# A new order for the level steps, the passes, the issues and TensorE's turns in a fused attention and 4-bit feed-forward layer

## What was changed

The four tables are replaced. The numbers of clips, adds, scalings, passes, DMA issues, rounds and units are the same; only their places differ. In the new TensorE table a "+" joins two rounds into one turn. Before, the 40 rounds of maxima and scores made 20 turns of two; now 16 of them stand in eight such turns and 24 stand alone. Ahead of the first layer norm VectorE had 52 level steps and now has 57; between it and the end 45 (16 clips, 29 adds and scalings) and now 40 (13 and 27). ScalarE had 47 passes ahead of the layer norm's root and now has 52.

```diff
--- before.py
+++ after.py
@@ -691,35 +691,21 @@
             mm.then_inc(down_s, 1)
 
 
-ACT_TERMS = (8, 4, 5, 5, 4, 0, 0, 0, 0, 3, 4, 0, 1, 1, 0, 0, 1, 0, 0, 3, 0, 1, 0, 0, 0, 0, 3, 1, 3, 1, 12, 8, 11, 2,
-            3)
-
-DVE_PLAN = ("ccacca", "accaccaas", "c", "", "c", "", "a", "", "c", "c", "", "", "c", "", "", "c", "a", "s", "", "a",
-            "ca", "cc", "sc", "s", "aaacsasccc", "sacascc", "cas", "accasccacssaacascc", "sccaacas", "sccaacccassaa",
-            "a", "sasas")
-
-POOL_PLAN = "cscscocsccmcscmcsscmssssxsccmscccmscssmcsmscsmsss"
+ACT_TERMS = (7, 6, 6, 5, 2, 1, 0, 1, 2, 1, 0, 6, 1, 0, 2, 0, 0, 1, 0, 2, 0, 0, 0, 1, 0, 0, 2, 3, 3, 2, 14, 0, 10, 0,
+            6)
+
+DVE_PLAN = ("cccacaa", "ccaccacacc", "", "c", "a", "c", "", "", "", "", "", "", "ca", "", "", "ca", "c", "s", "cas",
+            "ca", "", "c", "c", "a", "ssccasasc", "sacascsacc", "casc", "sacaccacaacssccsaa", "casc", "ccaasscacs",
+            "", "aasaasas")
+
+POOL_PLAN = "ccccocsscmscxcmscscmcsscssmsscscmsccsmcsmcsssmsss"
 
 MERGED = tuple(range(4, 20, 2))
 
-def pair_of(kind, k):
-    return [((kind, 2 * k), (kind, 2 * k + 1))]
-
-
-def mixed(m, s):
-    return [(("m", m), ("s", s))]
-
-
-def one(*turns):
-    return [((turn[0], int(turn[1:])),) for turn in turns]
-
-
 PE_ORDER = (
-    pair_of("m", 0) + pair_of("m", 1) + one("v4") + pair_of("m", 2) + one("v5") + pair_of("m", 3) + one("v6")
-    + pair_of("m", 4) + one("v7") + pair_of("m", 5) + one("t0") + mixed(12, 0) + mixed(13, 1) + mixed(14, 2) + mixed(15, 3)
-    + one("c0") + mixed(16, 4) + mixed(17, 5) + one("c1") + mixed(18, 6) + mixed(19, 7) + one("c2", "t1") + pair_of("s", 4) + one("c3")
-    + pair_of("s", 5) + one("c4") + pair_of("s", 6) + one("c5", "n0") + pair_of("s", 7) + one("c6", "n1") + pair_of("s", 8)
-    + one("c7") + pair_of("s", 9) + one("c8", "n2", "c9"))
+    "m0+m1 m2+m3 v4 m4+m5 v5 m6 m7 m8 m9 v6 v7 m10+m11 t0 s0 s1 s2+m12 m13 s3 m14 s4 c0 m15 s5 s6 c1 m16 "
+    "m17+s7 m18 m19 c2 s8+s9 t1 c3 s10+s11 s12 s13 c4 s14 s15 c5 n0 s16 s17 n1 s18 c6 s19 c7 c8 c9 n2")
+PE_ORDER = [tuple((r[0], int(r[1:])) for r in turn.split("+")) for turn in PE_ORDER.split()]
 
 COPY_AT = (3, 6)
```

## What the kernel has to compute

```python
x = x + attention(x, Wq, Wkv, Wo) + bo;  x = layernorm(x)        # 1024 x 512
w = NF4_CODE[q.reshape(-1)]                                      # 16 levels
w = w.reshape(-1, 64) * absmax[:, None]                          # Wg, Wu: 1792 x 512, Wd: 512 x 1792
h = silu(x @ Wg.T) * (x @ Wu.T)
x = x + h @ Wd.T;  x = layernorm(x)
```

## Baseline

| | before |
|---|---|
| time, median of 3 (lowest to highest) | 164.33 us (164.19 to 164.69) |
| the profiled execution's own time | 165.16 us |
| its span, slowest core (all cores) | 163.4 us (159.1 to 163.4) |
| TensorE matmuls busy | 112.9 us (69%) |
| VectorE busy | 126.4 us (77%) |
| ScalarE busy | 110.7 us (68%) |
| GpSimd busy | 37.0 us (23%) |
| chain that ended last: ScalarE, VectorE, TensorE, DMA | 27%, 25%, 21%, 14% |

### Its profile

One profiled execution on the slowest core, in us unless ns is written; L12 is line 12 of the kernel. 1 busy time (PEld: TensorE's weight loads), 2 busy tenths in 40 slices (PEclk: granted clock), 3 DMA queues, 4 the chain that ended last, 5 costly groups with the idle time before them and its releaser, 6 DMA issues.

```text
span 163.4 us, 2206 instructions; the slowest of 8 cores (159.1 to 163.4 us)
## 1 busy us (share of the span) xinstructions
PE 112.9 (69%) x844; PEld 72.1 (44%) x844; DVE 126.4 (77%) x146; ACT 110.7 (68%) x124; POOL 37.0 (23%) x57
## 2 busy tenths in 40 slices
PE   0039996269873579657839985469997987962970
PEld 0023595036541143434324432159997977430420
DVE  3335169989999655699999954759979799999932
ACT  3635529974373522699996997979999993997000
POOL 2000835012020000042314452405333411420000
PEclk9999999957999555999995999955999999999597
DMA  5999999999742300066987509997899989485001
GB/s 138 238 326 305 317 342 308 233 331 342 179 155 104 128 6 0 0 128 213 314 187 234 219 13 215 276 261 255 151 275 303 322 180 326 84 212 222 4 0 64
DMA packets 9371, 32.30 MB, mean 198 GB/s; under 512 B 1296, under 2 KB 1552, under 8 KB 9232
## 3 DMA queue, kind: packets, MB, share of 16 engines
q0 software_dynamic: 7200, 26.22, 55.5%
q1 hardware_dynamic: 2160, 5.94, 12.1%
HBM read 27.69 MB, written 0.26 MB: 171 GB/s over the span
## 4 chain that ended last, share of the span: by engine, by line
ACT 27%; DVE 25%; PE 21%; DMA 14%; issue 7%; SPq 3%; DVEq 0%; ACTq 0%
DMA w_all<-codes 11%; ACT ring L247 9%; ACT w_all L247 8%; DVE piece_max L415 7%; PE ps L543 5%; ACT probs L318 5%; PE ps L548 5%; PE ps L689 4%; DVE w_all L379 4%; DMA ring<-ring 3%; PE ps L616 3%; DVE w_all L374 3%; DVE piece_max L417 2%; DVE ring L359 2%; DVE ring L362 2%
## 5 line engine op out<-in xcount | busy, mean ns | idle before, releaser
L247 ACT ACTIVATE ring<-ring 128x1024 f32<-128x1024 f32 x42 | 44.1, 1050 | 15.8 <-DVE ring L359 15.8
L247 ACT ACTIVATE w_all<-w_all 128x1024 f32<-128x1024 int32 (+1 forms) x42 | 44.0, 1048 | 7.1 <-DVE ring L362 7.0
L543 PE MATMUL ps<-kT,q_zero 32*128 32x512 f32 (+1 forms) x96 | 20.7, 678 | 16.3 <-DVE piece_max L415 7.8
L676 PE MATMUL ps<-x1T,w_all 128*128 128x128 f32 x224 | 28.1, 291 | 3.2 <-DVE hidT L475 2.5
L676 PEld LDWEIGHTS ps<-x1T,w_all 128*128 128x128 f32 x224 | 27.6, 206 | 4.0 <-DVE hidT L475 2.9
L374 DVE TENSOR_TENSOR w_all<-ring,w_all 128x1024 f32<-128x1024 f32 x21 | 25.5, 1217 | 3.4 <-DMA ring<-ring 3.3
L318 ACT ACTIVATE probs<-ps 128x1024 f32<-128x1024 f32 (+1 forms) x20 | 18.1, 941 | 11.0 <-PE ps L564 10.9
L379 DVE SCALAR_TENSOR_TENSOR w_all<-w_all,scales_sb 128x1024 f32<-128x1024 f32 x21 | 25.4, 1216 | 0.0
L415 DVE TENSOR_REDUCE piece_max<-ps 128x2 f32<-128x1024 f32 x16 | 19.2, 1218 | 6.8 <-PE ps L560 3.6
L217 POOL DMA_DIRECT2D scales_sb<-scales x21 | 16.8, 801 | 28.7 <-DVE w_all L379 28.7
L209 POOL DMA_DIRECT2D w_all<-codes x18 | 10.4, 587 | 49.9 <-DVE ring L362 34.4
(11 more groups left out here) (57 smaller groups left out, 97.5 us busy)
## 6 DMA issues: line engine op xcount, KB each, us to landing
scales_sb<-scales POOLq DMA_DIRECT2D x21, 512.0 KB, 6.5
w_all<-codes POOLq DMA_DIRECT2D x18, 512.0 KB, 8.0
ring<-ring POOLq DMA_DIRECT2D x8, 512.0 KB, 6.5
xT_sb<-xT SPq DMA_DIRECT2D x4, 512.0 KB, 10.5
w_all<-codes SPq DMA_DIRECT2D x3, 512.0 KB, 10.5
wq_sb<-wq SPq DMA_DIRECT2D x1, 1024.0 KB, 14.7
wo_sb<-wo POOLq DMA_DIRECT2D x1, 1024.0 KB, 17.1
wkv_sb<-wkv SPq DMA_DIRECT2D x1, 512.0 KB, 6.7
```

Source lines behind the costliest of these rows:

```text
L247: act.activation(of, source, ACT.Prelu, bias=b, scale=a, alpha=alpha).then_inc(term_d, 1)
L543: mm = pe.matmul(ps[:, bank + a, col:col + n], q_zero[rows, h, blk * P:(blk + 1) * P], kT[rows, h, k0:k0 + n], start=True, stop=k0 + n < 2 ...
L676: mm = pe.matmul(ps[:, 2 * (s % 2) + which, j * TOK:(j + 1) * TOK], w_all[:, n, c0 + j * P:c0 + (j + 1) * P], x1T[:, c, :], start=c == 0, ...
```

## Forecast, written ahead of the run

The prediction took VectorE to bound the second half, but not the middle. From 164.3 us it took 4.2 off, added 1, took 1.5 off and added about 1 of new waits: 160.6 us, range 156.5 to 165.5 us.

## Measured

The changed kernel takes 154.93 us (154.52 to 155.61, four runs) against 164.26 us of the kernel before in the same comparison. In a second comparison, beside 164.46 us of the kernel before, the same kernel took 153.02 us (150.98 to 154.26), a ratio of 0.9226 (0.9135 to 0.9317); why the two differ is said at the end. The profiled execution of the first comparison took 155.61 us; its slowest core has a span of 153.3 us, 10.1 us less than before.

What follows compares the result with a forecast made beforehand.

Steps and rivals of the forecast that it cites:

- The step that failed: Middle stage before the first layer norm: some 1.5 us back, against about 1 us on the norm's chain and 1 us of waits.
- the middle stage 1.5 us back: Middle stage: products start before both banks are read, two exponentials precede the second transposition; some 1.5 us back if TensorE keeps up.
- the layer norm's chain: Right ahead of the first layer norm: a longer run of ScalarE passes and VectorE steps adds about 1 us.
- new waits: Place not given: about 1 us of new waits added in the sum.
- single waits (2.2 us, 4.2 us): VectorE's waits in the middle: 2.2 us for a mixed turn's products, later 4.2 us for the transposed context.
- extra steps: Before the second normalisation: of three extra steps, about 3 us fit into the 4.2 us wait.
- The step that was right in mechanism and size: Three clips and two heavier steps move from behind the first layer norm to ahead: about 4.2 us off the bound stretch.
- the bound behind the layer norm: From the first layer norm to the end VectorE's level work sets the time: busy 29.1 of 30 us, 120 to 150.
- The strongest rival: Middle stage: twelve single turns at 1.2 GHz add 8 us, moved steps return 4: 168 us; chance of slower 0.20.

## Looking back

### Why the prediction was wrong, and where it was right

**The main cause.** The prediction said 160.6 us, 2.3% faster, with 156.5 us as the lower end. The change was worth 9.3 us (164.26 to 154.93), and 11.4 us when measured again (164.46 to 153.02), because TensorE's turns and the tables of the other engines were laid out for one another. Neither half gains by itself. With the three other tables new and the old turns the kernel took 167.97 us (ratio 1.0195); with the new turns and the other tables old, but for four passes moved by one exponential, 174.4 us beside 165.72 us before (the mean of its two faster executions). Were the two effects added up, +3.5 and +8.7 us, the kernel would be 12 us slower; it is 9 to 11 us faster. The profiles show it, in us on the slowest core and, in brackets, by the median over eight cores:

| kernel | to the end of the first layer norm | from there to the end |
|---|---|---|
| before | 107.0 (106.3) | 53.9 (52.4) |
| changed, first and second measurement | 102.8 (100.0), 102.3 (99.5) | 47.8 (48.1), 46.9 (46.2) |
| new level tables, old turns | 118.3 (115.7) | 46.2 (46.2) |
| new turns, old level tables | 117.8 (113.8) | 52.1 (54.2) |
| changed, five steps and passes put back | 100.3 (98.9) | 50.5 (50.5) |
| changed, ten pairs of rounds joined | 108.2 (107.6) | 46.2 (46.2) |
| before, mixed turns split | 110.7 (104.4) | 51.3 (51.5) |

**What makes them belong together.** Each engine does its list in order, and in the middle stage every list waits for another: a pass of ScalarE for a clip of VectorE, a maximum of VectorE for a turn of TensorE, a turn for the banks that exponentials and maxima free. With new turns and old tables one pass stood ahead of two ready exponentials and waited 5.12 us for its clip; TensorE then waited 4.88 us for the exponentials' banks and VectorE 4.21 us for TensorE. In the changed kernel the longest wait of VectorE in that stage is 1.33 us. The Trainium skill, PSUM — Partial Sum Buffer, section "Engine vs sequencer instructions", says that the queues of ScalarE, VectorE and GpSimd are strictly first in, first out, and that matmuls start and end in program order; by that rule a misplaced entry holds up all behind it, and the traces agree with the three waits just given.

**The step that failed: what the new order itself gives ahead of the layer norm.** The prediction gave the middle stage 1.5 us back, set about 1 us on the layer norm's chain and 1 us for new waits, so that the layer norm would end some 0.5 us later. It ended 4.2 us earlier on the slowest core and 6.4 us earlier by the median, with five more level steps ahead of it. With the five steps and passes put back, the kernel still took 155.55 us against 164.46: 8.9 us come from the new order alone, where the prediction had 0.5 us (1.5 back, 1 of new waits). By the medians 3.0 of the 6.4 us lie between the two sets of maxima (28.8 to 25.8 us) and 3.2 us from there to the second normalisation (24.3 to 21.1 us). From 56 to 72 us VectorE and ScalarE are busy 14.7 and 13.9 of 16 us, against 11.1 and 8.2. The size was taken from single waits (2.2 us, 4.2 us) instead of from the idle time of the whole stage: all that VectorE did not work in these 16 us, 4.9 us, and ScalarE's 7.8 us, was open to a better match. A smaller slip: four extra steps stand ahead of the second normalisation (53, before 49), not three.

**The step that was right in mechanism and size: five steps from behind the layer norm.** The prediction took about 4.2 us off there and set 1 us on the layer norm's chain. Behind the layer norm the kernels in which 45 steps stand there need 50.4 to 50.6 us once their waits for merging transfers are taken off (53.9 - 3.3 before; 50.5 with the steps put back; 52.1 - 1.7 with the new turns and old tables; 51.3 - 0.9 with split turns), and where 40 steps stand there and VectorE sets the end it is 46.2 us. That is 4.3 us. Ahead of the layer norm the steps cost 0.6 us by the medians (99.5 against 98.9). As a time, the move was worth some 3 us: 155.55 us with the steps put back, 153.02 us for the changed kernel in the same comparison (ratios 0.9406 and 0.9226, with intervals that don't meet).

**A term that was missing: the merging transfers.** VectorE's adds waited 3.3 us behind the layer norm for GpSimd's accumulating transfers, which stood in the profile before (3.4 us idle ahead of line 374). That is the slowest core; over the eight cores it is 0.5 to 3.3 us, with a median of 1.7. The sum left it out, and after the change no core waits there. Which table did it is open. The kernels without the wait all have the new tables of VectorE, ScalarE and GpSimd together, and those with it, the new turns (1.7 us) and the split turns (0.9 us) on the old level tables, have the three old ones. No kernel ran in which GpSimd's order alone was old or new.

**What took a part back: TensorE at a lower clock.** The prediction saw VectorE as the bound behind the layer norm to the end. In the first profile TensorE ran from 104.65 to 147.85 us without a wait, and the stretch took 47.8 us instead of 46.2 us. Behind the layer norm the account of the slowest core is then -4.3 (steps) -3.3 (merges) +1.6 (TensorE) = -6.0 us, measured -6.1. This bound is not the kernel's alone: measured again, the same kernel needed 46.2 us on seven of eight cores, as gate and up took some 3 us less. Ahead of the layer norm, the second half of the output projection took 3.78 us instead of 1.98 on the slowest core, at a granted clock of 0.50 instead of 1.00: another 1.8 us lost. Only one more core had that (3.66 us); on the other six it took 1.98 us, and their layer norms end at 97.4 to 100.7 us.

**The strongest rival** was that single turns, using half of TensorE's row groups, would put 8 us on the middle stage at the low clock. Before, products of a maximum (L543) and a score (L548) in one turn did run side by side:

```profile
53.72 1.22 PE L543 MATMUL ps<-kT,q_zero 32*128 32x512 f32 x2 [1.63 <-DVE piece_max L415]
53.74 1.22 PE L548 MATMUL ps<-q_zero,kT 32*128 32x512 f32 x2
```

The Trainium skill, TensorEngine Tiling (Array Packing), section "Key Properties", says that different tiles can load weights and multiply in parallel, and those two lines agree. In the changed kernel the price was paid and still came out well: joining ten neighbouring pairs again took the kernel to 158.94 and 159.7 us in its two faster executions (ratio 0.9649, against 0.9226). In the kernel before, splitting the eight mixed turns gave 167.6 us, 1.3% slower, and there the rival's mechanism is seen at work: two cores at a clock of 0.50 took 29.8 and 30.2 us between the two sets of maxima, six at 0.74 to 0.87 took 25.1 to 27.1 us, against 28.4 to 29.2 us before. Whether splitting pays depends on the clock and on the tables beside it.

**What stays open.** The runs treat the tables of ScalarE, VectorE and GpSimd as one; which of them would be enough beside the new turns wasn't tried, and the order of the issues alone may be worth something or nothing. Nor were the exact old ScalarE passes with the new turns, as that order waits on itself. What sets TensorE's clock in the one comparison and not in the other isn't shown.

### What to carry to other kernels

When several engines work down fixed lists that wait for one another, judge a new set of orders as a whole: half of it can lose 2 to 5% while all of it gains 6 to 8%. Size the gain from the idle time of every engine over the whole stage, waits for transfers included, and not from the longest single waits. Work moved ahead of a synchronising step into idle time paid here, some 3 of the 4.3 us that it took off; the engine that bounds the stretch once the first is relieved limits what comes of it. Look at all cores before a reading of the slowest is trusted, and set kernels against each other within one comparison: the same kernel took 154.93 us in one and 153.02 us in another.

### What the runs showed of the hardware that was not expected

TensorE's granted clock differed between two measurements of the same kernel, and took a value between its two usual ones. In the first profile of the changed kernel TensorE ran gate and up without a pause from 104.65 us and was granted 0.80 to 0.88 between 105 and 134 us on all eight cores; in the second, the same matmuls, nearly as unbroken, were granted 0.92 to 1.00 between 105 and 131 us. By shorter stretches, core 0 of the first profile and then core 1 of the second (the stretch and its length, the busy time of PE, PEld, VectorE, ScalarE and GpSimd with their instructions, the granted clock, the DMA share and GB/s):

```profile
105.00:109.00 4.00, 4.00 (x20) 4.00 (x20) 3.79 (x5) 4.00 (x5) 1.39 (x3) 0.50 0.71 260
110.00:114.00 4.00, 4.00 (x38) 4.00 (x38) 3.90 (x5) 4.00 (x5) 0.23 (x2) 1.00 0.99 162
115.00:132.00 17.00, 17.00 (x130) 17.00 (x129) 17.00 (x20) 14.28 (x17) 5.37 (x8) 0.81 0.85 228
133.00:135.00 2.00, 2.00 (x18) 1.84 (x17) 0.98 (x3) 1.94 (x3) 0.57 (x1) 1.00 0.71 287
```

```profile
105.00:109.00 4.00, 4.00 (x21) 4.00 (x21) 3.79 (x6) 4.00 (x6) 1.13 (x2) 0.50 0.92 330
110.00:131.00 21.00, 21.00 (x191) 21.00 (x190) 20.41 (x23) 20.56 (x24) 5.94 (x11) 1.00 0.87 227
```

Both start at 0.50 (1.2 GHz) and rise to 1.00 (2.4 GHz). The first then holds 0.81 for 17 us, with TensorE busy all the time before and after the fall; the second stays at 1.00. This value fills 26 to 45 of the single microseconds on each of the eight cores of the first profile, 16 to 20 on two cores of the profile before, and at most 3 on any core of the six other profiles. On the slowest core the 224 matmuls took 30.3 us in the first profile and 27.7 us in the second. With them the stretch behind the layer norm grew from 46.2 to 48.1 us by the medians, which is about the 1.9 us between 153.02 and 154.93 us.

What sets the 0.81 stays open. A slow stretch of TensorE just before is not enough: six of the eight cores of the first profile took 1.98 us for the second half of the output projection, and ran gate and up in 30.1 to 30.8 us all the same, while the kernel with the old turns took 3.1 to 3.7 us for that half on all its cores and 27.1 to 27.9 us for gate and up.
